# Graph attention on 8 cores: the row of query constants summed from its two parts, and four scalings moved together

**Trace summary.** The page is one execution under the profiler, slowest core; times in us unless marked ns, Lnnn a source line. Parts: engine busy times, 40 slices in busy tenths (PEclk is TensorE's granted clock), DMA queues, the critical chain, the costliest instruction groups (busy, mean ns, idle before and its releaser), DMA issues.

```text
span 236.9 us, 2732 instructions; the slowest of 8 cores (235.4 to 236.9 us)
## 1 busy us (share of the span) xinstructions
PE 230.5 (97%) x1008; PEld 186.9 (79%) x1008; DVE 193.1 (82%) x208; ACT 136.1 (57%) x153; POOL 1.8 (1%) x10
## 2 busy tenths in 40 slices
PE   4999999999999999999999999999999999999995
PEld 3638887888888888888888888888888878888884
DVE  0367969664989888889886969999997999997962
ACT  2067863718767777766689979756319854100300
POOL 3000000000000000000000000000000000000000
PEclk9988999999999999999999999999999999999999
DMA  4999992253728375564842223224433540000022
GB/s 109 320 317 333 219 324 108 89 178 91 261 94 266 100 257 123 231 191 166 260 100 83 89 93 86 91 90 104 160 92 90 109 159 0 0 0 0 3 87 90
DMA packets 10333, 32.95 MB, mean 139 GB/s; under 512 B 1232, under 2 KB 1872, under 8 KB 9296
## 3 DMA queue, kind: packets, MB, share of 16 engines
q1 hardware_dynamic: 10320, 32.78, 44.4%
HBM read 31.73 MB, written 1.05 MB: 138 GB/s over the span
## 4 chain that ended last, share of the span: by engine, by line
PE 91%; DVE 4%; issue 2%; DMA 1%; ACT 1%; DVEq 0%; ACTq 0%
PE duo L243 53%; PE solo L243 30%; PE solo L262 3%; PE solo L256 3%; DVE scores L661 2%; DVE parts L543 1%; DMA scores<-opening 1%; PE duo L281 1%; DVE hq L543 0%; ACT hq L450 0%; DVE sums L676 0%; PE duo L306 0%; DVE solo L687 0%; DVE rows L811 0%; PE duo L334 0%
## 5 line engine op out<-in xcount | busy, mean ns | idle before, releaser
L243 PE MATMUL duo<-hq,parts 128*128 128x512 f32 x480 | 112.3, 390 | 0.0
L243 PEld LDWEIGHTS duo<-hq,parts 128*128 128x128 f32 x480 | 89.9, 188 | 18.7
L243 PE MATMUL solo<-turned,parts 128*128 128x512 f32 x192 | 46.8, 392 | 0.0
L243 PEld LDWEIGHTS solo<-turned,parts 128*128 128x128 f32 x192 | 36.0, 188 | 8.1 <-issue 0.7
L543 DVE TENSOR_TENSOR parts<-raw,parts 128x1024 fp32r<-128x1024 f32 x32 | 38.9, 1219 | 0.0
L243 PE MATMUL solo<-hq,parts 128*128 128x512 f32 x144 | 35.6, 392 | 0.3 <-DVE solo L687 0.3
L423 ACT ACTIVATE parts<-raw 128x1024 fp32r<-128x1024 f32 x32 | 33.3, 1048 | 0.0
L243 PEld LDWEIGHTS solo<-hq,parts 128*128 128x128 f32 x144 | 26.8, 188 | 6.2 <-DVE solo L687 0.7
L627 DVE TENSOR_TENSOR scores<-duo,rows 128x1024 f32<-128x1024 f32 x16 | 19.6, 1224 | 11.6 <-PE duo L243 11.4
L428 ACT ACTIVATE duo<-row_bc 128x1024 f32<-128x1024 f32 x16 | 16.4, 1027 | 21.6 <-DVE scores L627 21.6
L440 ACT ACTIVATE scores<-scores 128x1024 f32<-128x1024 f32 x16 | 16.9, 1056 | 13.3 <-DVE scores L661 13.2
(11 more groups left out here) (98 smaller groups left out, 176.3 us busy)
## 6 DMA issues: line engine op xcount, KB each, us to landing
raw<-stream SPq DMA_DIRECT2D x32, 512.0 KB, 4.1
rows<-adj_chunks SPq DMA_DIRECT2D x8, 1024.0 KB, 7.1
scores<-weights SPq DMA_DIRECT2D x14, 256.0 KB, 8.0
rows<-x SPq DMA_DIRECT2D x4, 256.0 KB, 7.1
rows<-x SPq DMA_DIRECT2D x1, 1024.0 KB, 8.5
out<-rows SPq DMA_DIRECT2D x3, 256.0 KB, 2.0
scores<-opening SPq DMA_DIRECT2D x2, 192.0 KB, 2.7
out_bias<-bm SPq DMA_DIRECT2D x1, 256.0 KB, 14.6
```

Of the source, the lines that this page charges most:

```text
L243: last = nc.tensor.matmul(to, w(a), m(b), start=start and n == 0, stop=stop and n == len(PARTS) - 1, skip_group_check=seeds)
```

**Old kernel.**

| what | value |
|---|---|
| time, median of 3 runs | 238.66 us |
| profiled execution: its time, its span (slowest core) | 238.68 us, 236.9 us |
| spans of the 8 cores | 235.4 to 236.9 us |
| PE busy (matmul) | 230.5 us, 97% |
| VectorE (DVE) busy | 193.1 us, 82% |
| ScalarE (ACT) busy | 136.1 us, 57% |
| granted clock, cores 0 to 3 and 4 to 7 | 1.000, 0.995 |

**Computes.**

```python
def attention(query, key, value, adj, Wq, bq, Wk, bk, Wv, bv, Wm, bm):
    q = query @ Wq.T + bq
    k = key @ Wk.T + bk
    v = value @ Wv.T + bv
    scores = jnp.einsum('nd,md->nm', q, k) / N ** 0.5
    scores = scores * adj
    scores = jnp.where(jnp.abs(scores) < 1e-05, -1e9, scores)
    prob = jax.nn.softmax(scores, axis=-1)
    return jnp.einsum('nm,md->nd', prob, v) @ Wm.T + bm

h = jnp.maximum(layernorm(x), 0.0)          # x is 4096 x 512, adj 4096 x 4096
out = x + attention(h, key, value, adj, ...)
```

**Patch.** The constants in `row_bc` are split into two fp32r parts in `hq[:, 3, :, :]`, a buffer whose content is used up by then (a copy by ScalarE, a subtraction by VectorE). The one fp32 product of ones with `row_bc` becomes two fp32r products with `ones_hi`, which stand two quarters later in the k = 2 group of q Wk. ScalarE's `seed(1)` moves behind the four high parts of q Wk. VectorE's `fade(1)` to `fade(3)` move ahead of a split of a piece of values, next to `fade(0)`.

```diff
--- before.py
+++ after.py
@@ -99,7 +99,7 @@
         m_ready, m_hi, m_lo = sem("m_ready"), sem("m_hi"), sem("m_lo")
         q_ready, q_hi, q_lo = sem("q_ready"), sem("q_hi"), sem("q_lo")
         qk_ready, qk_hi, qk_lo = sem("qk_ready"), sem("qk_hi"), sem("qk_lo")
-        c_parts, c_row, c_here = sem("c_parts"), sem("c_row"), sem("c_here")
+        c_parts, c_hi, c_lo, c_row, c_here = (sem(s) for s in ("c_parts", "c_hi", "c_lo", "c_row", "c_here"))
         seeded, pair_ready, scored, abs_done, steep, masked, low_done = (
             sem(s) for s in ("seeded", "pair_ready", "scored", "abs_done", "steep", "masked", "low_done"))
         ones_split, bias_parts, bias_hi, bias_lo, bias_ready, bias_added, x_biased = (
@@ -149,6 +149,10 @@
         def piece_ready(eng, s):
             eng.wait_ge(piece_hi, s + 1)
             eng.wait_ge(piece_lo, s + 1)
+
+        def c_split(part):
+
+            return hq[:, KC - 1, part, :]
 
         def bias_split(part):
 
@@ -299,14 +303,16 @@
                     weight_ready(pe, WK, k)
                     pe.wait_ge(q_hi, k + 1)
                     pe.wait_ge(q_lo, k + 1)
-                    if k == KC - 2:
-
-                        pe.wait_ge(c_parts, 1)
-                        pe.wait_ge(ones_ready, 1)
-                        nc.tensor.matmul(bank(3), ones[:, :], row_bc[:, :], start=True, stop=True).then_inc(c_row, 1)
                     for e in range(KC):
                         if k == 0:
                             pe.wait_ge(m_lo, e + 1)
+                        if k == KC - 2 and e == 2:
+
+                            pe.wait_ge(ones_split, 1)
+                            pe.wait_ge(c_hi, 1)
+                            pe.wait_ge(c_lo, 1)
+                            nc.tensor.matmul(bank(3), ones_hi[:, :], c_split(0), start=True, stop=False)
+                            nc.tensor.matmul(bank(3), ones_hi[:, :], c_split(1), start=False, stop=True).then_inc(c_row, 1)
                         last = three(bank(4 + e), lambda a: weight_part(WK, a, k)[:, e * P:(e + 1) * P],
                                      lambda b: turned[:, k, b, :], k == 0, k == KC - 1)
                         if k == KC - 1:
@@ -484,14 +490,17 @@
                     nc.scalar.activation(turned[:, o, 0, :], bank(o), ACT.Identity, bias=vecs[:, 0, o:o + 1]).then_inc(q_hi, 1)
                 piece_to_hi(2)
                 piece_to_hi(3)
+                act.wait_ge(c_parts, 1)
+                nc.scalar.activation(c_split(0), row_bc[:, :], ACT.Copy).then_inc(c_hi, 1)
                 act.wait_ge(c_row, 1)
+                act.wait_ge(c_lo, 1)
                 nc.scalar.activation(row_bc[:, :], bank(3), ACT.Copy).then_inc(c_here, 1)
                 act.wait_ge(c_here, 1)
                 seed(0)
-                seed(1)
                 for e in range(KC):
                     act.wait_ge(qk_ready, e + 1)
                     nc.scalar.activation(hq[:, e, 0, :], bank(4 + e), ACT.Copy).then_inc(qk_hi, 1)
+                seed(1)
                 act.wait_ge(pool_set, 1)
 
 
@@ -604,6 +613,8 @@
 
                 to = sums[:, 1, :]
                 link(nc.vector.tensor_scalar(to.rearrange("p (h c) -> p h c", h=2), first_wm, vecs[:, 2, 0:1], None, ALU.mult))
+                dve.wait_ge(c_hi, 1)
+                less_hi(c_split(1), c_lo, row_bc[:, :], c_split(0))
                 for k in range(1, KC):
                     last = nc.vector.scalar_tensor_tensor(out=to, in0=raw_weight(WM, k), scalar=vecs[:, 2, k:k + 1], in1=to,
                                                           op0=ALU.mult, op1=ALU.add)
@@ -759,11 +770,9 @@
 
                 prob_lo(11)
                 shift(13)
-                fade(0)
+                for d in range(KC):
+                    fade(d)
                 piece_to_lo(PAIRS + 12)
-                fade(1)
-                fade(2)
-                fade(3)
 
                 prob_lo(12)
                 shift(14)
```

**Estimate beforehand.** The prediction took TensorE to bound the kernel where the change acts. Gains of 0.40 us at the constants and 0.44 us at the scalings, 0.84 us off 238.66, gave 237.8 us, range 237.3 to 238.5.

**Effect.** Run time stayed within half a per cent, down by 0.39%.

The changed kernel takes 237.28 us (median). Its ratio to the kernel before is 0.9961, 95% interval 0.9947 to 0.9975: 0.93 us faster (0.60 to 1.26), where 0.84 us was forecast. Taken off the 238.66 us on which the forecast stands, that is 237.73 us, where 237.8 was forecast. The two plain medians (238.66 and 237.28 us) lie 1.4 us apart, but two of the seven executions of before took about 259.5 us, a length at which the later runs of the same kernel had a granted clock of 0.88 on two or more cores; without them its median is 238.34 us, 1.06 us above that of the changed kernel, and the ratio with its interval is what is used here.

The account below looks back on a forecast made before the run.

Parts of the forecast that it names:

- Passes of the constants' product: Constants in q Wk: two one-pass products at 0.46 us replace the fp32 product's 0.86 us on the chain, saving 0.40 us.
- The split is free at its new place: k = 2 group of q Wk: both parts exist by about 39.75 us, TensorE's third quarter comes at 40.4, no wait expected.
- VectorE's and ScalarE's longer queues do no harm: Around q Wk: VectorE's delay of about 1.05 us fits its 1.97 us idle; the second seed isn't needed until over 4 us later.
- the way to a slower kernel: Start of the scores: longer VectorE queue and late seed make TensorE wait more than 1 us, giving about 239.3 us.
- The hole at the scalings: Matmul after the quarter at 189.21 us starts at 190.34 instead of 189.90; back-to-back scalings remove this 0.44 us hole.
- Both gains reach the end whole: Later stages stay bound by TensorE, so the 0.84 us sum arrives at the end whole; either hole may survive in part.

**Why the prediction was right, and which terms were off.**

**The cause.** The kernel became 0.93 us faster (ratio 0.9961, interval 0.9947 to 0.9975) because TensorE, which bounds it, had about 1.06 us less to get through: 0.46 us at the constants and 0.60 us at the scalings, in the mean of eight cores. With the constants' part alone the kernel took 0.9979 of the time before (0.9969 to 0.9990), with the scalings' part alone 0.9964 (0.9950 to 0.9977), and each left the other's stretch as it was to 0.03 us. That the two gains are separate and add up is shown by these stretches of the traces; the times alone (0.50 us and 0.86 us each alone, 0.93 us together) are too blurred for it.

**The sum.** Forecast were 0.40 and 0.44 us, 0.84 in all, and 237.8 us. Direction and mechanism held, and the total came out near, but both terms were too small, and for one reason: each priced the interruption of TensorE's stream and not the matmuls behind it, which start later or further apart than 0.227 us for a while.

**Passes of the constants' product: term mis-sized, 0.40 us forecast, 0.46 found.** The forecast took the fp32 product at the 0.86 us that the chain of waits gave it. Up to the second matmul behind it that is what it costs; the matmuls after that start 0.227 to 0.236 us apart for a while and lose 0.04 us more. Counted from start to start over all of them the fp32 product takes 0.90 us, and the two products in its place 0.45 us (forecast at 0.46), with no loss behind them. The Trainium skill, page "FP8 and Floating Point Precision", section "TensorE Precision Notes", states four passes for true fp32; the trace agrees, with 0.86 to 0.90 us against 4 x 0.227 = 0.91. Put back at the new place, the fp32 product brought the stretch from q Wk to the scores back to 11.82 to 11.91 us (changed kernel: 11.37 to 11.40), so the passes are the cause there, and neither the place nor the later second seed is.

**The split is free at its new place: right.** The forecast had both parts ready about 0.65 us before TensorE came for them. In the trace the low part ended 0.65 us before the first of the two products started, and 0.43 us before its weight load. With the same two products six matmuls earlier, TensorE waited for VectorE's low part, the stretch grew to 12.30 to 12.38 us (before the change: 11.82 to 11.91), and the whole kernel was left with 0.12 us of its gain, not clear of noise (ratio 0.9995, 0.9985 to 1.0006).

**VectorE's and ScalarE's longer queues do no harm: right.** The idle time of VectorE ahead of q Wk's low parts fell from about 2.0 to 0.6 us and that of ScalarE ahead of the high parts from 0.84 to 0.38 us, on all cores; neither reached zero. The stretch of the scores, which the later second seed could have delayed, kept its 88.46 to 88.48 us. So the way to a slower kernel, a wait of over 1 us at the start of the scores, didn't come about.

**The hole at the scalings: term mis-sized, 0.44 us forecast, 0.60 found.** The forecast priced the hole ahead of the second quarter of the block's twelve matmuls, which is 0.46 us by its starts, and stopped there. Behind it TensorE lost another 0.15 us: the second matmul started 0.34 us after the first in place of 0.227, the next five 0.234 us apart, so that nine matmuls that take 2.04 us took 2.65. No second wait is in it: the last quarter started 0.23 to 0.24 us after its predecessor on all eight cores. The likely reason is that TensorE had lost the lead of its weight loads, which start 0.22 us ahead of their matmul in a full stream and together with it behind the hole (both at 189.26 us on core 1); no run tests this. The Trainium skill, page "PSUM — Partial Sum Buffer", section "Engine vs sequencer instructions", says that VectorE's queue is strictly first in, first out. The trace agrees: the 1.21 us split of a piece of values stood ahead of the second scaling, which ended at 189.21 us while TensorE could have gone on at 188.80; the split itself wasn't used by TensorE for over 8 us after its end, even at its later place, and moving it behind the scalings closed the hole with no work removed.

**Both gains reach the end whole: right by the trace, open by the time.** The stretches between and behind the two places are the same to 0.03 us. The timed interval, 0.60 to 1.26 us, holds both the 0.84 us forecast and the 1.06 us of the trace. One thing that blurs the time lies ahead of the change: from its first matmul to the transposes TensorE took 12.6 to 14.2 us from core to core, over the profiled executions of all kernels here.

**What to carry to other kernels.**

On an engine that is never idle, size a change by the starts of a fixed run of instructions across it, not by one row's duration or the share that the chain of waits gives it: the difference holds the passes, the holes and the slower starts behind them (0.15 us behind a hole of 0.46). When an operation is split to save passes, put its use where the split's time has passed anyway; with the same products six matmuls earlier the stretch was 0.95 us longer, and 0.49 us longer than with the single fp32 product. Where an engine idles for moments behind a busy helper, look in the helper's queue for work whose user comes much later. Before a later lateness is put down to a second wait, look at the single starts: a late operation that ended before its user's turn held nothing back.

**What was not expected of the hardware.**

After a hole of 0.46 us TensorE didn't go on at its full pace: the second matmul behind it started 0.34 us after the first, on all eight cores, and the nine matmuls around the hole lost 0.13 to 0.15 us beyond it.

The time of the whole kernel is blurred by about 1 us ahead of the changed code: 12.63 to 14.24 us from the first matmul to the transposes, over all profiled cores. Two things are in it. TensorE waits there for weights from memory, for up to 1.5 us at once on some cores and not at all on others. And its first sixteen matmuls, of 256 columns each, start 0.427 us apart at first and 0.216 us apart later: 3 to 13 of the fifteen steps took the long time and 0 to 8 the short one, from core to core, with a granted clock of 1.00 in the rows of that stretch (3 to 10 us) on every core. What sets the turn isn't shown.

In the profiled execution of before, the clock that the throttle granted to cores 4 to 7 was below full in the same early stretch (0.81 at 17 to 20 us on core 7, between the two levels of 1.2 and 2.4 GHz in the mean). TensorE had been busy all the time from 10 to 17 us there, but so it had on core 0, whose clock stayed at 1.00. The transposes and the product behind them took 5.1 us on core 7 in place of 4.5. In the profile of the changed kernel they took 4.50 to 4.52 us on every core, and the lowest mean clock of a core was 0.998 (before: 0.995). Why the clock fell in the one execution and hardly in the other, the runs don't show.
